# Copying one half of a PSUM accumulator on VectorE instead of all of it on ScalarE, at the end of each of 15 contexts

**Trace summary.** One profiled execution on the slowest core, in us unless ns is written; L12 is line 12 of the kernel. 1 busy time (PEld: TensorE's weight loads), 2 busy tenths in 40 slices (PEclk: granted clock), 3 DMA queues, 4 the chain that ended last, 5 costly groups with the idle time before them and its releaser, 6 DMA issues.

```text
span 732.6 us, 14849 instructions
## 1 busy us (share of the span) xinstructions
PE 688.3 (94%) x5041; PEld 404.5 (55%) x5041; DVE 566.8 (77%) x1001; ACT 507.9 (69%) x636; POOL 387.4 (53%) x462
## 2 busy tenths in 40 slices
PE   2798999999999999999999999999999999899997
PEld 2645545455545554555455545554555455478886
DVE  3876969686969696869787878788876866877776
ACT  1406776767676767676867686767776777688885
POOL 6559185865474736463646364636464143747100
PEclk9859999999999999999999999999999999999999
DMA  5724091716061606060606060606021202010000
GB/s 158 182 71 55 3 123 47 106 64 88 26 77 34 85 25 85 25 85 25 85 25 85 25 85 25 85 25 85 25 44 25 43 26 58 27 27 2 14 3 14
DMA packets 73992, 40.33 MB, mean 55 GB/s; under 512 B 61309, under 2 KB 68501, under 8 KB 73957
## 3 DMA queue, kind: packets, MB, share of 16 engines
q1 hardware_dynamic: 73525, 39.77, 32.3%
q10 hardware_dynamic: 432, 0.10, 0.1%
HBM read 26.65 MB, written 0.52 MB: 37 GB/s over the span
## 4 chain that ended last, share of the span: by engine, by line
PE 73%; DVE 7%; POOL 6%; ACT 5%; DMA 5%; issue 3%; SPq 1%; ACTq 0%; DVEq 0%; POOLq 0%
PE S L1217 24%; PE A L1237 22%; PE X L1276 10%; PE S L1373 4%; PE A L1390 3%; ACT nullrow L705 2%; DMA early<-in_Wkv_dram 2%; DVE PP L967 2%; PE X L1390 2%; ACT S L674 1%; ACT PP L679 1%; POOL wl L501 1%; DMA zTh<-z_hi 1%; PE A L1160 1%; PE X L1154 1%
## 5 line engine op out<-in xcount | busy, mean ns | idle before, releaser
L674 ACT ACTIVATE S<-S,mb 125x896 f32<-125x896 f32 x192 | 187.7, 978 | 153.3 <-PE S L1217 151.1
L967 DVE TENSOR_TENSOR PP<-S,PP 125x896 f16<-125x896 f32 x192 | 208.2, 1085 | 107.5 <-ACT PP L679 107.4
L1019 DVE TENSOR_REDUCE mx<-X 128x1 f32<-128x500 f32 x336 | 215.8, 671 | 16.5 <-PE X L1276 10.0
L1237 PE MATMUL A<-PP,z_hi 125*128 125x448 f16 x768 | 208.6, 353 | 0.0
L679 ACT ACTIVATE PP<-S 125x896 f16<-125x896 f32 x192 | 175.7, 915 | 5.6
L1276 PE MATMUL X<-zTh,qh 128*128 128x500 f16 x336 | 130.5, 394 | 12.4 <-DVE mx L1019 9.3
L1237 PE MATMUL A<-PP,z_lo 125*128 125x448 f16 x384 | 124.0, 353 | 0.0
L1237 PEld LDWEIGHTS A<-PP,z_hi 125*128 125x128 f16 x768 | 74.5, 98 | 71.0 <-ACT Af L765 2.4
L475 POOL TENSOR_TENSOR An<-Af,Rb 128x896 f32<-128x896 f32 x16 | 33.3, 2082 | 145.7 <-DMA Rb<-r_scratch 145.7
L1217 PE MATMUL S<-qh,zTh 128*128 128x448 f16 x384 | 104.0, 352 | 5.2 <-DVE PP L967 5.1
L1217 PE MATMUL S<-qh,zTl 128*128 128x448 f16 x384 | 104.0, 352 | 0.0
(11 more groups left out here) (203 smaller groups left out, 1132.4 us busy)
## 6 DMA issues: line engine op xcount, KB each, us to landing
raw<-ctx_dram SPq DMA_DIRECT2D x16, 750.0 KB
Rb<-r_scratch SPq DMA_DIRECT2D x16, 448.0 KB, 3.6
wst<-in_w_dram SPq DMA_DIRECT2D x16, 256.0 KB, 3.3
early<-in_Wkv_dram SPq DMA_DIRECT2D x2, 512.0 KB, 14.4
early<-in_Wq_dram SPq DMA_DIRECT2D x1, 512.0 KB, 5.5
Wo_s<-in_Wo_dram SPq DMA_DIRECT2D x1, 512.0 KB, 12.4
zTh<-z_hi SPq DMA_TRANSPOSE x32, 3.3
zTl<-z_lo SPq DMA_TRANSPOSE x32, 3.4
```

What stands on the lines that cost most here:

```text
L674: act.activation(s, s, ACT.Exp, bias=mb[:, p, c:c + 1]).then_inc(e_done, 1)
L967: dve.tensor_tensor(Pl[:, k, :].rearrange("p (a r) -> p a r", a=2), S[0:CK, 2 * (c % 2):2 * (c % 2) + 2, 0:HR], Ph[:, k, :].rearrange("p ( ...
L1019: dve.reduce_max(mx4[:, np_].rearrange("q k t -> q (k t)")[:, j:j + 1], X[:, j % 2, 0:KB], AX).then_inc(mx_red, 1)
L1237: ins = mm(A[:, a, 0:HR], z[:, p, c, :], q[:, k, a * HR:(a + 1) * HR], start=(c == 0 and n < 2), stop=(c == NC - 1 and n >= 4))
```

**Old kernel.**

| | before |
|---|---|
| median of 3 runs | 734.19 us (733.60 to 734.87) |
| profiled execution, own time | 734.41 us |
| its span, first to last instruction | 732.6 us (1.8 us lie around it) |
| mean granted clock of TensorE | 0.977 of full speed |
| TensorE busy | 688.3 us, 94% |
| VectorE busy | 566.8 us, 77% |
| ScalarE busy | 507.9 us, 69% |
| GpSimd busy | 387.4 us, 53% |

**Task.**

```python
q = xn @ Wq;  k, v = jnp.split(cn @ Wkv, 2, axis=-1)     # cn: normed context, 1500 x 128
sim  = jnp.einsum('bhid,bhjd->bhij', q * scale, k)       # null key in front
attn = jax.nn.softmax(sim, axis=-1)
out  = jnp.einsum('bhij,bhjd->bhid', attn, v) @ Wo       # then norm, gate, residual
...
y    = expert_ffn(x)                                     # 8 experts, one-hot choice
```

**Patch.** ScalarE's copy moves only the first bank of A. The second bank is copied by VectorE in a new piece `a_half`, written ahead of the last `sub` of a context's program, with a semaphore of its own. Whoever waited for `a_copied` at a seam (the first `pv` on TensorE, the transfer of Af on SP) now waits for both. Everything else keeps its engine and its order.

```diff
@@ semaphores
+        a2_copied = sem("a2_copied")
@@ sync, body
                 if f["tail"]:
                     wait_ge(a_copied, b)
+                    wait_ge(a2_copied, b)
@@ scalar, a_copy
-                act.activation(Af[:, :].rearrange("d (a r) -> d a r", a=2), A[:, :, 0:HR],
-                               ACT.Copy).then_inc(a_copied, 1)
+                act.activation(Af[:, 0:HR], A[:, 0, 0:HR], ACT.Copy).then_inc(a_copied, 1)
@@ vector
+            def a_half(b, b_ge1):
+
+                dve.wait_ge(pv_done, NC * b + NC)
+                if b_ge1:
+                    dve.wait_ge(an_done, b)
+                dve.tensor_copy(Af[:, HR:R], A[:, 1, 0:HR]).then_inc(a2_copied, 1)
+
@@ vector, body
+                    if c == NC - 1 and f["main"] and f["prep"]:
+                        a_half(b, f["tail"])
@@ tensor, pv
                     if b_ge1:
                         pe.wait_ge(a_copied, b)
+                        pe.wait_ge(a2_copied, b)
```

**Predicted.** TensorE was taken to set the pace, with time to win only in its pauses at seams. 2.59 + 1.38 - 0.26 = 3.71 us less than 734.41 gives 730.70, less 0.22 for the median: 730.5 us, range 729.5 to 732.9.

**Effect.** Run time went down by 0.54%.

The changed kernel took 729.74 us in the median of six runs (729.09 to 731.80); the kernel before took 734.11 us in six runs beside it. The medians lie 4.4 us apart, where 3.7 were forecast. The ratio on record, which is not exactly that of the two medians, is 0.9946 with a 95% interval of 0.9934 to 0.9958: 4.0 us faster, between 3.1 and 4.8. The profiled execution is the slowest of the six, 731.80 us with a span of 730.0. It must be compared with the profile before (734.41 us, span 732.6) stretch by stretch, not by its end.

What follows compares the result with a forecast made beforehand.

Steps and rivals of the forecast that it cites:

- ScalarE's copy is halved: At each seam ScalarE's copy lets its successor start after 0.43 us instead of 0.80, saving 0.37.
- Plain seams: Seams without a projection: maximum and j = 2 come 0.37 us earlier, pause 0.98 to 0.61; seven count, 2.59 us.
- Projection seams: Six seams with a projection that `aux` follows: the 0.23 us lost ahead of `aux` is regained, 1.38 us in all.
- the inferred releaser: Ahead of `aux` at projection seams: TensorE's pause of 0.49 us, unnamed in the profile, is its wait for `take_y` (`y_done`).
- VectorE's copy costs nothing: Ahead of `sub`: VectorE's half copy, about 0.6 us, fits its 2.27 us of idle time and costs nothing.
- The advice of the Trainium skill: Rule against the change: give work to ScalarE where VectorE is saturated; VectorE is busier, 77% against 69%, so it would lose.
- TensorE's wait costs nothing: Ahead of the first `pv` after a seam: the added wait, some 0.11 us, is covered, or costs up to 0.11 at non-plain seams.
- SP's wait: Ahead of the transfer of Af: the added wait costs 0.16 + 0.10 = 0.26 us on two chains (0 to 0.4).
- Context 2's wait longer by 0.56: In context 2: TensorE's wait for the transpose should grow by about 0.4 + 0.16 us, a sign of the forecast.
- Between these, inside a context, it runs through: TensorE between 99 and 606 us: apart from the listed pauses it never stands still, so time is only in those.

Runs made afterwards that it cites:

- experiment 6: Kernel before, with the projection sent to the other bank of X, so `aux` j = 1 instead of j = 0 waits for `take_y`; no copy changed: 731.19 us.
- experiment 1: Changed kernel without VectorE's half copy and the waits for it, that half of Af filled with ones once: 729.95 us.
- experiment 2: Changed kernel, but ScalarE copies as many columns as before; VectorE's half copy and both waits stay: 733.67 us, ratio 1.0000 to the kernel before.
- experiment 3: Changed kernel with four further, long satisfied waits on TensorE at the place of the new one: 728.48 us.
- experiment 8: Three builds run again side by side: changed kernel 729.97 us, changed kernel with four more TensorE waits 729.99, kernel before with the whole copy on VectorE 726.71.
- experiment 7's first kernel: Kernel before, with only ScalarE's order changed, the high half ahead of the whole copy of A: 730.28 us.

**Why the prediction was right.**

The time, 729.74, lies 0.8 us under the forecast of 730.5 and inside the range of 729.5 to 732.9. Step by step:

- **ScalarE's copy is halved: right.** 0.52 us, with its successor 0.43 behind it, which are the numbers of the row it was read from the earlier trace rows.
- **Plain seams: right.** 0.37 a seam was predicted and 0.36 to 0.38 measured, at seams 0, 3, 5, 7, 9, 11 and 13. The pause at j = 2 came to 0.70 instead of 0.61. The missing 0.09 came off ahead of it: `pv` stood 0.30 behind `aux` j = 0 while its weights waited for the copy, and stands 0.21 behind now (the rows below). Pause and wait share the 0.37, so that the wait was worth nothing by itself, as predicted.
- **Projection seams: right in cause, 0.02 short in size.** The pause went whole, and the inferred releaser is confirmed by experiment 6. It gave 0.25 a seam. The sum took only the 0.23 lost ahead of `aux`. The matmul that starts from a standstill also holds its successor longer: 0.23 us from `aux` to `pv` before, 0.21 after (0.24 and 0.21 in the rounded rows below).
- **VectorE's copy costs nothing: right.** 0.61 us, ended ahead of the high half, with 1.37 us of cover left (1.3 was forecast); experiments 1 and 2 show it by the time. VectorE's share rose from 77 to 79%, and the kernel became faster. The advice of the Trainium skill that the prediction weighed against the change (Perfetto Trace Analysis, Optimizing Scalar/DVE Operations) is for a saturated VectorE. The trace shows 1.37 us of idle time at this place even with the copy in it, so the advice does not decide here.
- **TensorE's wait costs nothing: right**, by experiments 2 and 3. Its price is smaller than the 0.11 us put on it, some 0.05.
- **SP's wait: mis-sized.** 0.16 + 0.10 us were put in the sum. From the end of the weights' issue to that of the transfer of Af it took 0.43 us before (the issue below ends at 140.95, the next is at 141.38) and 0.52 after (142.76 to 143.28, in experiment 8): some 0.08 for the wait in the loop. On the other chain, at seam 14 and outside the loop, SP's timeline gives 0.10 us before and 0.11 after for the same distance: 0.01. So 0.09 us stand where the sum has 0.26.
- **Context 2's wait longer by 0.56: not testable.** It was 0.6 to 2.2 us in builds whose seams are equal.
- **"Between these, inside a context, it runs through": wrong, without effect on the sum.** The view of the earlier trace rows also has the eight waits of `sim` shown above, 4.1 us, and six of the projection for ScalarE's `queries_null`, 1.6 us in all. Both are as long after (4.2 and 1.6), so the seams' gain is what was predicted; but the pauses on which the prediction was built are not all that TensorE has there.

The rows for these readings: `aux` j = 0 and the first `pv` on TensorE before, at seam 7 and behind seam 6, and the last issue of weights on SP before;

```profile
355.07 0.38 PE L1276 MATMUL X<-zTh,qh 128*128 128x500 f16 x1
355.37 0.55 PE L1237 MATMUL A<-PP,z_hi 125*128 125x448 f16 x2
```

```profile
320.99 0.54 PE L1237 MATMUL A<-PP,z_hi 125*128 125x448 f16 x2
```

```profile
140.51 0.44 SPq L352 DMA_DIRECT2D wst<-in_w_dram  x1
```

and the same matmuls after, at seam 7 and behind seam 6 (there `aux` is at 320.55, as shown above):

```profile
354.85 0.38 PE L1287 MATMUL X<-zTh,qh 128*128 128x500 f16 x1
355.06 0.54 PE L1248 MATMUL A<-PP,z_hi 125*128 125x448 f16 x2
```

```profile
320.76 0.54 PE L1248 MATMUL A<-PP,z_hi 125*128 125x448 f16 x2
```

On the seams the forecast was 2.59 + 1.38 = 3.97 us, and 4.1 came. Less SP's 0.26 that made 3.71 in all; with 0.25 a projection and SP's 0.09 it would have been 2.59 + 1.50 - 0.09 = 4.0. The medians gave 4.4 in the first comparison and 4.0 in the second, so what the medians give beyond the seams is within their scatter.

**What to carry to other kernels.**

Look for the instruction that stands between two others of one chain on a busy engine's fixed order, and for the engine that idles in just that stretch, whatever its share of the whole span: here the busier engine took the copy and even all of it for nothing. Price each seam by what stands last there: the same 0.37 us gave 0.37 at one kind of seam and 0.25 at the other, where no more than that stood on the path. And compare builds by distances between repeated marks in the trace: those repeated to 0.01 us where medians of equal seams lay 1.3 us apart.

**What the runs showed of the hardware.**

- In these rows an instruction follows its predecessor later when it reads that one's result (that this is the reason is not shown by a run of its own): ScalarE's 896-column high half came 0.97 us behind the exponential it reads (0.98 in experiment 7's first kernel), and 0.80 behind a copy it does not read. The copy itself, which reads nothing of the exponential, came 0.89 behind it. A copy between the two thus cost less than its own row says: 0.72 of 0.80 to the high half's start, and 0.69 on the path.
- Four further satisfied waits on TensorE made a weight load 0.2 us late, some 0.05 each, and no matmul; one on SP cost some 0.08 us at seam 1 and 0.01 at seam 14.
- One transfer's issue on SP took 0.43 us in one build and 1.69 in another at the same place of the program, and TensorE's wait behind it was 0.6 us and 1.7 to 2.2.
